# Earlier tile loads, grouped padding writes and a TensorE blend at the end of a mixture-of-experts layer

**Profile.** One profiled execution on the slowest core, in us unless ns is written; L12 is line 12 of the kernel. 1 busy time (PEld: TensorE's weight loads), 2 busy tenths in 40 slices (PEclk: granted clock), 3 DMA queues, 4 the chain that ended last, 5 costly groups with the idle time before them and its releaser, 6 DMA issues.

```text
span 303.1 us, 9067 instructions
## 1 busy us (share of the span) xinstructions
PE 275.4 (91%) x2678; PEld 246.3 (81%) x2678; DVE 204.8 (68%) x786; ACT 192.1 (63%) x518; POOL 179.1 (59%) x204
## 2 busy tenths in 40 slices
PE   5999999999999999969999999999999999999600
PEld 3786879787887878758898998899999999999600
DVE  1586749686768989687666674445544688888861
ACT  4497586776776776836365554566566655787742
POOL 2500121577777776766877767777655547676740
PEclk9999999999999999999999999999999999999955
DMA  5990101011111010233111233433313534553141
GB/s 148 340 298 26 38 3 37 27 64 39 40 60 36 33 44 29 75 89 91 45 46 38 74 107 110 117 107 100 107 46 124 158 115 150 170 174 123 49 173 35
DMA packets 23556, 27.93 MB, mean 92 GB/s; under 512 B 4250, under 2 KB 16584, under 8 KB 23510
## 3 DMA queue, kind: packets, MB, share of 16 engines
q1 hardware_dynamic: 19190, 18.82, 21.4%
q0 software_dynamic: 4320, 8.53, 8.3%
HBM read 16.17 MB, written 11.62 MB: 92 GB/s over the span
## 4 chain that ended last, share of the span: by engine, by line
PE 54%; DVE 15%; issue 10%; POOL 9%; SPq 5%; DMA 3%; DVEq 1%; POOLq 0%; ACT 0%; ACTq 0%
PE pair L726 17%; PE bank L743 8%; PE pair L743 8%; POOL routed_rows L393 7%; DVE k_feat L932 3%; PE pair L512 2%; PE pair L718 2%; PE pair L513 2%; PE pair L514 2%; PE bank L560 2%; PE bank L526 2%; DVE q_feat L932 2%; POOL inv_norm L378 1%; DVE st L959 1%; PE bank L588 1%
## 5 line engine op out<-in xcount | busy, mean ns | idle before, releaser
L877 ACT ACTIVATE h<-pair,w_t 128x128 f32<-128x128 f32 x284 | 81.2, 369 | 54.7 <-PE pair L726 54.6
L416 POOL DMA_INDIRECT expert_rows<-y_sb,xt x71 | 71.9, 1012 | 36.7 <-DVE y_sb L1238 22.2
L393 POOL DMA_INDIRECT routed_rows<-x,slot_of x64 | 69.2, 1081 | 27.0 <-issue 21.4
L726 PE MATMUL pair<-xtT,w_t 128*128 128x128 f32 x568 | 75.7, 276 | 0.9 <-DVE w_t L1229 0.8
L726 PEld LDWEIGHTS pair<-xtT,w_t 128*128 128x128 f32 x568 | 69.0, 192 | 1.7 <-DVE w_t L1229 1.5
L1229 DVE COPY w_t<-w_sb 128x516 f32 x71 | 32.0, 451 | 23.1 <-issue 22.0
L743 PE MATMUL pair<-w_sb,h 128*128 x288 | 38.6, 277 | 0.4 <-ACT h L877 0.4
L743 PE MATMUL bank<-w_sb,h 128*128 x280 | 37.6, 277 | 0.0
L793 ACT ACTIVATE expo<-pair 128x1024 f32<-128x1024 f32 x32 | 33.0, 1031 | 5.3 <-PE pair L514 3.0
L743 PEld LDWEIGHTS pair<-w_sb,h 128*128 128x128 f32 x288 | 35.0, 192 | 0.7 <-issue 0.6
L743 PEld LDWEIGHTS bank<-w_sb,h 128*128 128x128 f32 x280 | 34.0, 192 | 0.3 <-issue 0.2
(11 more groups left out here) (208 smaller groups left out, 490.0 us busy)
## 6 DMA issues: line engine op xcount, KB each, us to landing
xt<-routed_rows SPq DMA_DIRECT2D x71, 66.0 KB, 2.0
yb<-expert_rows SPq DMA_DIRECT2D x7, 512.0 KB, 3.4
x_tok<-in_L_attn_x_dram SPq DMA_DIRECT2D x8, 256.0 KB, 2.8
w_sb<-in_L_ffn_W_dram SPq DMA_DIRECT2D x1, 2048.0 KB, 9.4
out_dram<-z SPq DMA_DIRECT2D x7, 256.0 KB, 2.1
expert_rows<-y_sb,xt POOLq DMA_INDIRECT x71, 2.3
routed_rows<-x,slot_of POOLq DMA_INDIRECT x64
routed_rows<-pad_rows SPq DMA_DIRECT2D x8, 66.0 KB
```

Of the source, the lines that this page charges most:

```text
L393: pool.indirect_dma_start(out=xs_dram, out_offset=bass.IndirectOffsetOnAxis(ap=slot_of[:, s, t, k:k + 1], axis=0), in_=x2[:, s * T + t, :] ...
L416: pool.indirect_dma_start(out=y_dram, out_offset=bass.IndirectOffsetOnAxis(ap=xt_u[:, i % XR, D:D + 1], axis=0), in_=y_sb[:, i % YR, :], i ...
L726: mm = nc.tensor.matmul(B[i % 2][:, cols(c)], w1_t[:, i % WR, cols(c)], xtT[:, i % 2, :], start=True, stop=True)
L877: ins = nc.scalar.activation(h[:, i % 2, cols(c)], B[i % 2][:, cols(c)], ACT.Gelu, bias=w1_t[:, i % WR, F + c:F + c + 1])
```

**Timings so far.**

| what | before |
|---|---|
| median of 3 runs | 307.33 us |
| the profiled execution: time, span | 304.97 us, 303.1 us |
| TensorE, VectorE, ScalarE, GpSimd busy | 91%, 68%, 63%, 59% of the span |
| granted TensorE clock, 284 to 303 us | 0.58 (1.00 in every stretch from 140 to 284 us) |
| transposes of three tiles in a row | 200.20, 202.09, 203.99 us |
| last tile's result copied out (VectorE) | 286.02 us |
| last scatter issued, last blend loads issued | 287.44 us, 289.78 us |

**Computes.**

```python
x = layernorm(x + linear_attention(x))         # x: (8, 512, 128) float32, 16 heads
# then the expert layer, for every token:
top_v, top_i = top_k(gate_scores, 2)           # 2 of 8 experts
gate_probs = softmax(top_v)
h = gelu(x @ W1[e] + b1[e])                    # 128 -> 512, for each chosen expert
eo = h @ W2[e] + b2[e]                         # 512 -> 128
out = sum over the two experts of gate_prob * eo
x = layernorm(x + out)
```

**Patch.** The ring of tile buffers grows from 16 to 24 and the load distance from 4 to 9 tiles. The eight padding writes are issued in one block at step 14, instead of one per step from step 12. The blends of sequences 3, 4 and 5 start one step earlier. For token tiles 2 and 3 of sequence 7, TensorE forms the blend in PSUM by three matmuls each (the residual times the identity, and each expert's rows times a diagonal matrix of its weights). The four diagonals are made by VectorE at step 24. Between the last tile and these matmuls TensorE runs 48 transposes of the identity whose result is not used. VectorE takes the statistics, and ScalarE the normalization, from PSUM.

```diff
-    XR = 16
+    XR = 24
-    LOOK = 4
+    LOOK = 9
-    PADS_AT = 12
+    PADS_AT = 14
-    C_AT = {0: 47, 1: 51, 2: 55, 3: 59, 4: 63, 5: 67, 6: 71}
+    C_AT = {0: 47, 1: 51, 2: 55, 3: 58, 4: 62, 5: 66, 6: 71}
+    DIAG_AT = 24
+    WARM = 24
...
             for i in range(NT + 14):
-                if 0 <= i - PADS_AT < E:
-                    write_pad(i - PADS_AT)
+                if i == PADS_AT:
+                    for e in range(E):
+                        write_pad(e)
                 if i + LOOK < NT:
                     load_tile(i + LOOK)
...
+            def blend_last(t):
+                s = SEQS - 1
+                at = cols(t - 2)
+                pe.wait_ge(s_yb_last[t], 16)
+                nc.tensor.matmul(B[6][:, at], ident[:, :], x2[:, s * T + t, 0:D], start=True, stop=False)
+                nc.tensor.matmul(B[6][:, at], diag[:, t - 2, 0, :], yb[:, s % 2, t, 0, :], start=False, stop=False)
+                nc.tensor.matmul(B[6][:, at], diag[:, t - 2, 1, :], yb[:, s % 2, t, 1, :], start=False, stop=True)\
+                    .then_inc(s_blend, 1)
+
+            keep_warm(2 * WARM, B[7])
+            pe.wait_ge(s_diag, 4)
+            blend_last(2)
+            blend_last(3)
...
-                    ins = nc.scalar.activation(z[:, s % ZR, t, :], z[:, s % ZR, t, :], ACT.Identity,
+                    rows = B[6][:, cols(t - 2)] if s == SEQS - 1 and i == 1 else z[:, s % ZR, t, :]
+                    ins = nc.scalar.activation(z[:, s % ZR, t, :], rows, ACT.Identity,
...
+            def diagonals(s):
+                for t in range(2):
+                    for k in range(2):
+                        nc.vector.tensor_scalar(diag[:, t, k, :], ident[:, :], probs[:, s, t + 2, k:k + 1], None, ALU.mult)\
+                            .then_inc(s_diag, 1)
...
             last_half(0)
-            weigh_first(s, 2)
-            weigh_first(s, 3)
-            weigh_second(s, 2)
-            weigh_second(s, 3)
+            dve.wait_ge(s_out[s % ZR], 16 * (s // ZR))
+            dve.wait_ge(s_blend, 2)
+            for t in (2, 3):
+                nc.vector.bn_stats(st2[:, s % 2, t, :], B[6][:, cols(t - 2)]).then_inc(s_st2, 1)
+            last_half(1)
             shift_half(0)
-            last_stats(s, 2)
-            last_stats(s, 3)
-            last_half(1)
             shift_half(1)
```

More of the change, by code:

```diff
@@ L192, in build_layer @@
         z = sb("z", [P, ZR, T, D])
+        diag = sb("diag", [P, 2, 2, P])
         w1_t = sb("w1_t", [P, WR, CW])
@@ L240, in build_layer @@
         s_yb_last = [sem(f"s_yb_last{t}") for t in range(T)]
+        s_diag, s_blend = sem("s_diag"), sem("s_blend")
         s_z0, s_z, s_st2 = sem("s_z0"), sem("s_z"), sem("s_st2")
@@ L1288, in blend @@
                     shift_rows(s)
+            def diagonals(s):
[3 more added lines that the diff above has]
+                            .then_inc(s_diag, 1)
             for i in range(NT + 14):
                 at = DVE_TAIL.get(i)
+                if i == DIAG_AT:
+                    diagonals(SEQS - 1)
                 if at == "guard6_invert7":
```

**After the run.** Run time went down by 0.94%.

The kernel after takes 303.38 us as the median of 6 runs (302.64 to 303.75); the kernel before took 306.62 us in the same comparison. The ratio is 0.9906, with a 95% interval of 0.9879 to 0.9933: about 2.9 us faster (2.1 to 3.7).

The account below looks back on a forecast made before the run. The prediction took SyncE's issues, not TensorE, to bind the kernel between the two lists of tiles. Loads 2.3 us plus end 0.6 us made 2.9 us, 307.33 to 304.4 us, 8 in 10 between 302.9 and 306.1.

Parts of the forecast that it names:

- The main cause: Between the two lists of tiles, SyncE's issues bind the kernel, not TensorE; the longer load distance gains 2.3 us.
- The issue rate: From 171.22 us padding writes and tile loads alternate, about 1.09 us each, so a tile costs about 2.2 us of issue.
- the nine tiles and the block: Tiles 16 to 22 are loaded before SyncE waits for the counts; no tile waits for the padding writes' 8.7 us.
- What VectorE keeps: VectorE builds the second list in the same steps and keeps about 0.5 us of at most 2.8 us.
- The end: Four weighted passes of sequence 7 leave VectorE, which then waits for TensorE: 0.6 us gained of 1.1 us.
- the earlier slots: One GpSimd root moves out from between the last scatters, worth about 0.3 us, most of it taken back.
- a wait elsewhere: A wait for another root ahead of sequence 6's blend takes back most of the slots' 0.3 us.
- The diagonals: Made once in slack steps, they cost nothing on the path.
- The way it could have ended slower: Low clock at the blend delays the statistics some 2 us and the loads gain nothing: 309 us; slower 0.05.

Follow-up runs that it names:

- The slots alone: The kernel before with only the blends of sequences 3, 4 and 5 one step earlier: 305.94 us, ratio 1.0008.

**Why the prediction was right.**

**The main cause.** Between tiles 15 and 24 TensorE used to wait for tile loads that stood in SyncE's queue between padding writes: in this stretch its weight loads waited 1.7 us for them in the trace before, 2.2 us in another execution, and not at all after the change. With only the loads changed (24 buffers, distance 9, one block of padding writes) the kernel took 304.09 us, 2.3 us below the kernel before at 306.40 us (1.5 to 3.1 us), out of about 2.9 us for the whole change. The prediction gave 2.3 us to this part and 304.4 us in all; measured were 303.38 us. Of the 1.0 us between the two, 0.7 us is the starting point: the forecast counted down from 307.33 us, and in the comparison the kernel before took 306.62 us.

**The issue rate.** The prediction read a pace of 1.09 us per issue against a step of 1.90 us, by dividing 17.36 us by sixteen issues. Between the first start and the sixteenth lie fifteen distances, so the pace was 1.16 us, and a padding write with a tile load took 2.31 us, near the 2.25 us of TensorE's steps. The reading was slightly off; the argument holds with either figure. After the change the eight writes start 1.09 to 1.20 us apart, once 1.64 us, and take 8.76 us in all, near the 8.7 us forecast. The Trainium skill, "Perfetto Trace Analysis", section "What 'DMA-bound' means", says of a kernel bound by an issuing engine that its track is solid DMA slices. Here the slices do not show it: in the trace before most are 0.33 to 0.37 us long and the next begins 1.1 us or more after the start of the last, so it is the distance of the starts that has to be read.

**Which part of the edit does it.** The prediction credited the nine tiles and the block together. The runs separate them: a load distance of 5 instead of 4, and nothing else, took 304.74 us (1.7 us faster), and the block of eight padding writes alone, at the old distance, took 308.81 us (2.7 us slower), because tile 18 then waited 4.24 us behind the writes and TensorE, having stood so long, ran the next step at a clock of 0.50 (3.43 us instead of 1.90). So it is the lead of the loads that gains, and the block by itself costs. By the code, a distance of nine needs all eight writes ahead of tile 25's load, which waits for them. The larger ring alone, and distances between 5 and 9, were not run.

**What VectorE keeps.** The prediction counted eight steps from tile 16, with at most 2.8 us to gain, and left 0.5 us of it with VectorE's second list. Both figures were too small, and in the difference they nearly cancel, which is luck. The step ahead of tile 16 was stretched too (2.12 us, and 2.61 us in another execution), so the nine steps from tile 15 had 3.0 or 2.9 us to give; and in the kernel after they exceed 1.90 us by 1.2 us in one execution and 0.7 us in another. With VectorE's list spread over seven steps instead of five, tiles 15 to 24 took 17.13 us instead of 18.32 or 17.82 us, nine steps of 1.90 us. What was left of the wait after the change was therefore VectorE's, as forecast.

**The end.** The prediction counted 0.6 us from the blend by TensorE and nearly nothing from the earlier slots, whose gain a wait elsewhere was to take back. From the last tile's result to the last normalization pass the traces show 11.39 us before (11.58 us in another execution) and 10.54 us after (10.71 us). The slots alone left 11.15 us; no step gave it back in that trace, and yet the time did not move measurably (305.94 us, ratio 1.0008, interval 0.9984 to 1.0031). The rest, about 0.6 us, is the blend's, but only while the clock holds. With the blend alone the time was the same as before (305.85 us, ratio 0.9992): in the trace the clock fell to 0.50 within the matmuls, and they took 2.56 us instead of 1.58; three of the twelve executions have so low a mean clock (0.972 to 0.977). With 60 transposes ahead of them instead of 48, none of twelve was below 0.984, the traced end took 10.92 us, and the ratio was 0.9971 (0.9941 to 1.0001). So the 0.6 us is what the traces show; the times do not resolve it. The diagonals cost no step, as forecast: tiles 24 to 70 took 87.96 us before and 87.97 us after.

**The way it could have ended slower.** It needed a low clock at the blend, at a price put at 2 us, and loads that gain nothing. Without the 48 transposes the clock was indeed at 0.50, the six matmuls took 2.91 us instead of 1.58, and the kernel took 304.75 us at a ratio of 0.9965 instead of 0.9906, 1.8 us more; in the traces the end took 12.11 us instead of 10.54 or 10.71, 1.4 to 1.6 us more. So the price was about right. But the loads' gain stayed, and even the blend at the low clock ended below the kernel before.

**What the prediction did not see.** It took the trace of before as the typical execution. In that one, tile 1 came 5.46 us after tile 0; in another execution of the same kernel 7.08 us, and in the trace after also 7.08 us, with the clock at 0.50 between 136 and 138 us. Read span against span, the change gains only 1.9 us; the runs say 2.9. The forecast was worked out per stage, so this did not enter its sum.

**What to carry to other kernels.**

When one queue issues both urgent loads and work that could wait, compare the distance of its issues with the consumer's step. Here a deficit of 0.3 to 0.4 us per step over eight steps was mostly paid by one more tile of lead, given in advance, and grouping the other work without that lead made it worse. Work moved to an engine that has fallen idle has to be priced at the clock that the engine will then have: here the same six matmuls took 1.58, 2.56 or 2.91 us. Before spans of two traces are subtracted, a second execution of the same kernel shows which stages vary by themselves.

**What the runs showed of the hardware.**

- **The clock dips in the middle of a busy kernel, and not every time.** Around tile 0 TensorE waits several times, and in 9 of the 14 traces of this study the distance from tile 0 to tile 1 is 7.03 to 8.16 us, in the other five, two of them with the gaps filled, 5.46 or 5.47. In the kernel after the granted clock falls to 0.83 (134 to 136 us) and 0.50 (136 to 138 us), after a stretch in which TensorE was busy for 0.75 of 2 us (132 to 134 us). In the trace of the kernel before TensorE was busy for only 0.66 of 2 us (134 to 136 us) and the clock stayed at 1.00, so a thin stretch does not bring the fall each time. The Trainium skill, "TensorE: Matmul & The Clock Gate", Part 1, says that the clock gate follows how busy the engine has been and knows two levels; the windows at 1.00 and 0.50 agree.
- **Thirteen transposes in the gaps held it.** With 13 transposes of the identity where TensorE waits around tile 0, the same windows are at 1.00 and all four executions have a mean clock of 0.992 to 0.995, against 0.981 to 0.986 without. In the version that also spreads VectorE's list and runs 60 transposes ahead of the blend (301.12 us) it is 0.994 to 0.996. A transpose in a row costs 0.11 us (48 in 5.40 us), so what is filled is time in which TensorE stood.
- **A wait is paid twice.** With the block of padding writes alone TensorE waited 4.24 us for one load, and the granted clock was 0.67 and then 0.50 in the two windows behind it; that step took 3.43 us.
- **Nearly equal idle times end differently.** After the 48 transposes TensorE was idle for 1.77, 1.94 and 2.06 us in three executions; the clock held in the first two and fell in the third. Whether these 0.1 to 0.3 us or the moment decided is not shown.
- **Long groups on an engine off the path stretch the steps.** VectorE's second list in seven groups leaves every step at about 1.90 us; the same operations in five groups cost 0.7 to 1.2 us, although VectorE is busy for only 68% of the span.
